# Cross-attention: VectorE's normalising of a unit's weighted sums placed ahead of the row maxima of the same turn

### What does this kernel compute?

```python
x = _layernorm(x + _L0_attn_ref(x, ...), axis=-1)
x = _layernorm(x + _L0_xattn_ref(x, ctx_512, ctx_512), axis=-1)
x = _layernorm(x + _L0_ffn_ref(x, ...), axis=-1)

def _L0_xattn_ref(q, k, v):      # 32 query heads, 8 key/value heads, 16 channels each
    ...
    scores = jnp.einsum('bkgsd,bktd->bkgst', qh, kh) * scale
    attn = jax.nn.softmax(scores, axis=-1) / DROPOUT
    out = jnp.einsum('bkgst,bktd->bkgsd', attn, vh)
    ...
```

### What was edited?

In turns 3 and 13 VectorE issues the reciprocal and the multiply of the normalising before the two maxima of the turn, where before it issued them after. Nothing is added or removed, no wait is edited, and the other engines' programs stay as they are. The addition to x (turns 4 and 14) keeps its place.

```diff
@@ -1510,11 +1510,13 @@
                                 dve.wait_ge(x_added, 2 * u)
                         if stats_unit and s == 14:
                             dve.wait_ge(norm.stats_ready, norm_of[2] + 1)
+                        if s == 3 and not (first and q == 0):
+                            normalise(u - 1, 1)
+                        if s == 13:
+                            normalise(u, 0)
                         for ahead, i in max_turns(first, q, s):
                             if not (last and q + ahead > 3):
                                 reduce_max(u + ahead, (q + ahead) % 4, i)
-                        if s == 3 and not (first and q == 0):
-                            normalise(u - 1, 1)
                         if s == 4 and not (first and q == 0):
                             add(u - 1, b if q else b - 1, (q - 1) % 4, 1)
                         if stats_unit and s in (6, 8, 10, 12):
@@ -1525,8 +1527,6 @@
                             dve.wait_ge(norm.done, TT * (B - 1))
                         if use_unit and s in (6, 8, 10, 12):
                             norm.apply(dve, *norm_of, tiles=[s // 2 - 3])
-                        if s == 13:
-                            normalise(u, 0)
                         if s == 14:
                             add(u, b, q, 0)
```

### Where does the old version spend its time?

One profiled execution on the slowest core, in us unless ns is written; L12 is line 12 of the kernel. 1 busy time (PEld: TensorE's weight loads), 2 busy tenths in 40 slices (PEclk: granted clock), 3 DMA queues, 4 the chain that ended last, 5 costly groups with the idle time before them and its releaser, 6 DMA issues. The chain is left out here.

```text
span 2082.9 us, 30673 instructions
## 1 busy us (share of the span) xinstructions
PE 2002.0 (96%) x11828; PEld 1437.7 (69%) x11828; DVE 1376.5 (66%) x2216; ACT 776.8 (37%) x1914; POOL 531.4 (26%) x576
## 2 busy tenths in 40 slices
PE   7899999999999999999999989999999799999997
PEld 5777787877878778777787754343433378787775
DVE  3566666666566666666566678999989265555556
ACT  2323232232322323223232325888888621111111
POOL 3123132152141242143142252222221011111111
PEclk9999999999999999999999998999999999999999
DMA  4000100100101001001000000111110100000002
GB/s 161 1 1 11 36 1 11 36 1 11 36 11 36 2 11 36 1 11 37 1 11 4 6 14 18 25 25 30 27 25 13 32 16 15 30 15 30 15 16 81
DMA packets 58609, 46.89 MB, mean 23 GB/s; under 512 B 14448, under 2 KB 47216, under 8 KB 58480
## 3 DMA queue, kind: packets, MB, share of 16 engines
q1 hardware_dynamic: 58480, 45.11, 7.3%
HBM read 32.78 MB, written 4.19 MB: 18 GB/s over the span
## 5 line engine op out<-in xcount | busy, mean ns | idle before, releaser
L1258 DVE TENSOR_REDUCE a_raw_qks<-a_ps 128x1 f32<-128x512 f32 x512 | 323.3, 683 | 21.6 <-PE a_ps L697 19.1
L1235 ACT ACTIVATE x_prob<-a_ps 128x512 f32<-128x512 f32 x512 | 279.3, 607 | 69.6 <-PE a_ps L719 68.6
L65 PE MATMUL a_ps<-a_vg_hi,a_xT_lo 128*128 128x512 f32 x512 | 210.6, 411 | 2.0 <-DVE a_vg_lo L1483 2.0
L66 PE MATMUL a_ps<-a_vg_lo,a_xT_hi 128*128 128x512 f32 x512 | 201.2, 393 | 0.0
L67 PE MATMUL a_ps<-a_vg_hi,a_xT_hi 128*128 128x512 f32 x512 | 200.7, 392 | 0.0
L65 PE MATMUL a_ps<-a_xT_hi,a_qks_lo 128*128 128x512 f32 x384 | 157.8, 411 | 1.9 <-DVE a_xT_lo L1280 1.9
L1301 DVE SCALAR_TENSOR_TENSOR a_gate<-a_gate,a_ps 128x256 f32<-128x256 f32 x128 | 52.0, 406 | 156.4 <-ACT a_gate L1127 156.4
L578 POOL TENSOR_TENSOR a_f<-a_rs 128x8 f32<-128x8 f32 x32 | 6.4, 201 | 567.7 <-ACT a_flat L1155 567.7
L697 PE MATMUL a_ps<-a_xT_lo,a_xT_hi 64*128 64x512 f32 x384 | 145.0, 465 | 6.1 <-DVE a_raw_qks L1258 4.3
L67 PE MATMUL a_ps<-a_xT_hi,a_qks_hi 128*128 128x512 f32 x384 | 150.5, 392 | 0.0
L66 PE MATMUL a_ps<-a_xT_lo,a_qks_hi 128*128 128x512 f32 x384 | 150.4, 392 | 0.0
(11 more groups left out here) (180 smaller groups left out, 4578.7 us busy)
## 6 DMA issues: line engine op xcount, KB each, us to landing
a_raw_vg<-in_L_attn_Wv_dram SPq DMA_DIRECT2D x8, 512.0 KB, 4.4
a_raw_vg<-in_L_attn_Wg_dram SPq DMA_DIRECT2D x8, 512.0 KB, 6.4
a_raw_qks<-in_L_attn_Wo_dram SPq DMA_DIRECT2D x8, 512.0 KB, 3.6
a_xT_lo<-a_xT_lo SPq DMA_DIRECT2D x32, 128.0 KB, 2.3
out_dram<-acc SPq DMA_DIRECT2D x8, 512.0 KB, 3.2
x_values<-acc SPq DMA_DIRECT2D x13, 256.0 KB, 2.8
acc<-in_x_dram SPq DMA_DIRECT2D x3, 1024.0 KB, 9.5
f_raw_down<-in_L_ffn_down_w_dram SPq DMA_DIRECT2D x11, 256.0 KB, 2.8
```

Of the source, the lines that this page charges most:

```text
L65: pe.matmul(out, w_lo, x_hi, start=start, stop=False)
L66: pe.matmul(out, w_hi, x_lo, start=False, stop=False)
L1235: nc.scalar.activation(prob[par][:, s % 4, :], score_bank(q, s, par), ACT.Exp, scale=X_SCALE).then_inc(exp_done[par], 1)
L1258: nc.vector.tensor_reduce(nm[:, q % 2, i % 4, par, i // 4:i // 4 + 1], max_bank(u, q, i, par), AX.X, ALU.max, negate=True).then_inc(max_re ...
```

### How fast was the old version?

| | |
|---|---|
| median of 3 runs | 2089.59 us (2087.48 to 2090.12) |
| profiled execution, its own time | 2084.63 us |
| its span in the trace | 2082.9 us |
| TensorE busy | 2002.0 us (96%) |
| VectorE busy | 1376.5 us (66%) |
| ScalarE busy | 776.8 us (37%) |
| GpSimd busy | 531.4 us (26%) |
| row maxima on VectorE (L1258) | 512 of 683 ns, 323.3 us in all |

### Did it help?

The kernel needs nearly the same time, 0.21% less.

The changed kernel takes 2081.94 us (median of 11 runs, 2080.26 to 2085.69), the kernel before 2087.48 us in as many runs beside it. The ratio is 0.9979, with a 95% interval of 0.9971 to 0.9988: 4.4 us less, between 2.5 and 6.1. The profiled execution of the changed kernel spans 2079.5 us.

A forecast was written before the change was run, and what follows sets the result against it. The prediction took TensorE to set the cross-attention's pace, with VectorE close behind. Savings of 3.4 us (short waits) and 1.6 us (long waits) made 5.0 us of 2089.6 us: 2084.6 us, between 2080.5 and 2089.5.

The forecast's parts named there:

- What bounds the stage: Cross-attention: TensorE sets the pace, VectorE close behind; the change touches only the operand transposes' wait in turns 4 and 14.
- The sum that could be had: Operand transposes of turns 4 and 14: excess idle time of weight loads, 27 x 0.35 = about 9 us, is all recoverable.
- The short waits: Operand transposes of turns 4 and 14, 19 places: the whole 0.18 us each is saved, 3.4 us.
- The long waits: Turns 4 and 14, 8 places with VectorE late: 0.2 us saved of each 0.68 us, 1.6 us.
- The reason given for the long waits: Maxima pushed back by 0.7 us free their bank late; TensorE stops at turn 4 or 14's second score block instead.
- The level: Whole kernel: 5.0 us saved of 2089.6 us, giving 2084.6 us.
- over 0.2%: Whole kernel: faster by over 0.2%, chance 0.56.
- The other side: VectorE late more often: later maxima hold free score blocks, 0.3 us in 31 turns (9.3 us), about 2093.9 us; slower: 0.08.

### Why was the prediction right, and where a size was off?

The main cause of the measured outcome: VectorE normalises the weighted sums (a reciprocal and a multiply) ahead of the maxima of turns 3 and 13, so they leave their PSUM bank 1.1 to 1.3 us before TensorE comes to the operand transposes of turns 4 and 14, where it was 0.06 us before them, and TensorE no longer waits for that bank. Measured between the transposes of the weighted sums, which come once in each half of a unit, 14 half units with a turn 14 are 0.10 to 0.19 us shorter, and 12 with a turn 4 by 0.16 to 0.20 us. The stage, from its first transposes of weighted sums to its last, went from 368.74 to 364.13 us, 4.6 us less; the kernel's ratio of 0.9979 (0.9971 to 0.9988) is 4.4 us. With the normalising one turn later instead, the stage grew by 50.7 us and the kernel took 2134.9 us.

**What bounds the stage.** The prediction took TensorE as the pace and the wait of those transposes as the one thing touched. That held, outside the stretches in which VectorE is behind (below). With the move made in turn 3 alone, the 13 waits of turn 4 went, the 14 of turn 14 stayed, and the ratio was 0.9989 (0.998 to 0.9998). The Trainium skill, "TensorE: Matmul & The Clock Gate", section "Part 3: Packing small matmuls", says that matmuls start and end strictly in program order. The traces agree: while the transposes waited 0.66 us for VectorE, no later matmul started, though none of those needs that bank.

**The sum that could be had.** The prediction read about 9 us of waiting in 27 places, from the weight loads' idle time less that of loads which waited for nothing. Between the starts of the second score block and of the transposes the timeline gives 9.6 us, so the reading by differences was sound: 3.4 us in the 19 short places and 6.2 us in the 8 long ones, 0.59 to 0.88 us each.

**The short waits** were predicted to be saved whole, 19 x 0.18 = 3.4 us. At these transposes they were: 0.18 us each, with the multiply's end moved from 0.06 us ahead of the transposes to 1.1 to 1.3 us ahead. In 3 of the 6 places in turn 14, 0.09 us of it came back at the operand transposes two turns later, for which the profile names no releaser.

**The long waits** were predicted to keep most of their length, since the maxima, pushed back by 0.7 us, free their bank late and TensorE stops at the second score block: 0.2 us saved of each, 1.6 us in 8. TensorE did stop there, by 0.32 to 0.60 us in 8 places, all of them in turn 14. Such a turn became 0.17 us shorter, as the block now waits for one of the two maxima less than the transposes did (0.6 us) and the transposes follow 0.42 us behind the block. The half unit around it became 0.11 to 0.19 us shorter, 1.1 us in 8. This term was 0.5 us too high, and the 0.2 us had been put down without a working, so that they came so near is in part luck.

**The reason given for the long waits was too narrow.** The prediction laid what was kept to the delayed maxima, so an order that does not delay the first of them should have saved the rest as well. It did not: with the normalising between the two maxima the second block of turn 14 was on time, the one of turn 15 became late by 0.26 us in the same 8 places, and the ratio was 0.9977 (0.9968 to 0.9986), no better than the change. In these places VectorE is the limit. It comes out of turns 6 to 12 behind, because there it also does the layer norm's statistics and subtract-and-scale; in one such unit it had no idle time from turn 3 to turn 14. With this norm work cut from 512 to 16 columns the long waits went in either order: TensorE's standstill at the transposes fell from 5.4 to 1.2 us in the order of before, and in the changed order the second score block of turn 14 was late by no more than 0.05 us. Neither of the two orders tried gives back what the backlog costs: after the change the 8 short stretches with norm work still took 9.39 to 9.71 us, 0.3 to 0.7 us more than the same ones with the norm work cut. Norm work moved to other turns or to another engine was not tried.

**The level.** Predicted were 2084.6 us, measured 2081.94 us. Most of the difference is not the change's: the kernel before was at 2089.59 us in the three runs the prediction started from and at 2087.48 us in eleven. The forecast of 5.0 us less stands against 4.4 us by the ratio and 5.5 us between the medians. The gain is 0.21%, with an interval of 0.12 to 0.29%, so that it is over 0.2%, which the prediction held the likeliest, is not settled.

**The other side.** The strongest way to a slower kernel was that VectorE would be late more often than 8 times, so that pushed-back maxima would hold score blocks which ran freely. Nothing of the kind shows: outside the 8 places the second block of turns 4 and 14 is on time. Those are also the places that had a long wait to trade in.

### What carries over to other kernels?

Where two engines are both close to full, a wait between them can have two kinds of places in one line of the profile: split them by length before pricing a reordering. Here the short ones, where the releasing engine had idle time just before, were saved nearly whole by issuing the awaited work first; the long ones were that engine's backlog, and each of two reorderings moved most of them to the next wait. The gain of a reordering is read from the time between two marks of the same kind, not from the wait that vanished: here 9.6 us of waits at the transposes became 0.8 us, and 4.4 us were gained.

### What did the hardware show beyond that?

The norm's subtract-and-scale shrinks far less than its size: with a thirty-second of the columns it still took half the time. In 1260 to 1620 us 512 columns took 624 ns in the mean (most of them 0.53 or 0.54 us), 16 columns 370 ns in the order of before, where one took 1.17 us, and 310 ns in the changed order (most of them 0.28 or 0.29 us). The statistics shrank more: 683 ns against 168 ns. The Trainium skill, "VectorE: DVE Perf Modes", section "The TRN2 errata — SBUF-src ops pay a fixed extra latency per instruction", speaks of a fixed cost per instruction on operands in SBUF, which these times bear out; how much of the 0.28 us is that cost no run here separates.

Consecutive maxima overlap on VectorE: one takes 683 ns in the mean, and four in a row 2.47 us, 0.62 us each, so a sum of means overstates a run of them by a tenth.
